# Count groups of a graph kernel's build stage issued in pairs, and a finished tile's tail spread over two steps

## The chip, the cores and the metric

One core of one Trainium2 chip runs the whole program. The metric is the device time of one execution in microseconds (us).

## The reference, cut to what matters

A graph of 6250 nodes and 206250 edges (with self loops) goes through two graph convolutions and then a mixture of experts. The change touches the first convolution.

```python
norm = dis[row] * dis[col]                 # dis = 1/sqrt(degree)
h = z @ W
msg = h[row] * norm[:, None]
z = segment_sum(msg, col, num_segments=n) + b
z = batchnorm(relu(z), g0, bt0)            # statistics over all nodes
...
```

## The kernel before, in words

Nodes are in 49 tiles (NT) of 128. For 39 of them (NN) the sum over edges is a dense product: `build_stage` (L810) makes a matrix of edge counts between the tile's 128 nodes and all nodes, and multiplies it with h, kept in SBUF as a high and a low part (512 columns together). The other ten tiles (NG) are summed by gathers: 36 chunks of 128 edges each, whose rows of h GpSimd fetches by indirect DMA (`gather_load` L775, eight buffers), and which a one-hot matmul adds up in `edge_ps` (`gather_sum` L788). The same counts are stored as bytes for the second convolution.

The loop of the build runs over steps t, and each step over eight places q. In step t the counts of tile t are built and the products of tile t-1 are done, so the stages overlap:

- **VectorE** (L858 to L886) makes two one-hots for group q (`key_onehots` L846, `lo_onehots` L852; four buffers, so it runs up to four groups ahead of TensorE), then the gather one-hots of the place (`gather_onehot` L782). At places 2, 4 and 6 it casts an eighth of tile t-1's counts to bytes (L876). It waits for a byte buffer first (`byte_room` L840): there are four, so the cast of place 4 needs the store of place 0 of the same tile to have landed, and that of place 6 the store of place 2. Then come pieces of tails.
- **TensorE** (L889 to L918) issues for each q eight count matmuls of 98 columns into one of two PSUM buffers (L899), six products of 512 columns (L909; seven at place 7), the gather matmuls of the place (L796), and at some places the transposes of a tail.
- **ScalarE** (L921 to L951) copies each group's counts out of PSUM (L938), and casts the bytes of places 0, 1, 3, 5 and 7 (L947).
- **SP** (L954 to L976) stores the byte pieces in the order of q (L968), and each tile's finished z (L750).
- **GpSimd** issues the gathers in order; gather n waits until chunk n-8 has been summed (L777). It also writes 6.8 MB of zeros at the start (L982).

`chunks_at` (L799) spreads the 36 chunks of one gathered tile over the places of an interval of steps, which begin at t = 1, 5, 9, 13, 17, 20, 24, 28, 32 and 36 and end at 39: eight intervals of four steps, two of three. The first GFREE = 2 places of an interval have no chunk.

The **tail** of a finished tile is a chain over four engines: `stream_low` (L710, ScalarE, the low half scaled), `stream_add` (L719, VectorE, z), `stream_transpose` (L726, TensorE, two transposes), `stream_relu` (L734, ScalarE, two), `stream_stats` (L742, VectorE, two) and `stream_store` (L748, SP). Each of its buffers (`low_t`, `z_t`, `zt_ps`, `zt_t`) exists once, so each link waits also for the tile before it, in the order of `tail_order` (L758). Step t has the tail of tile a = t-2, and at the first step after an interval (t = 5, 9, 13, 17, 20, 24, 28, 32, 36, 39) that of the gathered tile k as well (`edge_tail` L753), ahead of it: its z at place 1, its transposes at place 2.

The second convolution (`product_stage`) uses the same helpers and isn't changed.

Of the kernel before, what the change touches and what calls it, by code (L numbers as in the profile page):

```python
# [23 lines left out]
F32 = mybir.dt.float32  # L24
# [6 lines left out]
ACT = mybir.ActivationFunctionType  # L31
# [355 lines left out]
def wait(engine, sem, value):  # L387

    if not isinstance(value, int) or value > 0:
        engine.wait_ge(sem, value)  # L390
# [351 lines left out]
def stream_stats(dve, t, m, s):  # L742
    dve.wait_ge(s.relu, 2 * (s.place[t] + 1))
    for c in range(2):
        dve.bn_stats(m.stats[:, c, t * 6:(t + 1) * 6], s.zt_t[:, c, 0:LAST if t == NT - 1 else P]).then_inc(s.stats, 1)  # L745
# [7 lines left out]
def edge_tail(t):  # L753

    return NN + GAT.index(t) - 1 if t in GAT[1:] else None
# [40 lines left out]
    pe.matmul(s.edge_ps[:], g.one[n % GONES][:], g.rows[n % GROWS][:].bitcast(F32R), start=False, stop=(c == CHUNKS - 1)).then_inc(s.chunk, 1)  # L796


def chunks_at(t, place):  # L799


    for k in range(NG):
        if GAT[k] <= t < GAT[k + 1]:
            i, places = (t - GAT[k]) * 8 + place - GFREE, (GAT[k + 1] - GAT[k]) * 8 - GFREE
            if i >= 0:
                return range(k * CHUNKS + i * CHUNKS // places, k * CHUNKS + (i + 1) * CHUNKS // places)
    return ()


def build_stage(nc, m):  # L810
# [4 lines left out]
    with ExitStack() as ctx:  # L815
# [40 lines left out]
        with nc.Block() as block:  # L856
            @block.vector
            def _(dve):  # L858
                with when(dve, m, GOOD):
                    dve.tensor_copy(g.ident[:], m.ident[:]).then_inc(g.ident_set, 1)  # L860
                    for t in range(NN + 2):
                        a, k = t - 2, edge_tail(t)
                        for q in range(GROUPS):
                            if t < NN:
                                wait(dve, s_group, t * GROUPS + (q - AHEAD + 1))
                                blocks = slice(t * UNITS + q * 8, t * UNITS + q * 8 + 8)
                                key_onehots(dve, key1[q % AHEAD], m.keyT[:, blocks])
                                lo_onehots(dve, lo1[q % AHEAD], m.loT[:, blocks])
                            for n in chunks_at(t, q):
                                gather_onehot(dve, n, m, g, s)  # L870
                            if 1 <= t <= NN and q in BY_VECTOR:
                                if q == BY_VECTOR[0]:
                                    dve.wait_ge(s_ev, t * GROUPS)
                                byte_room(dve, t - 1, q)
                                first, end = eighth(q)
                                dve.tensor_copy(bytes_[q % BYTES][:, 0:end - first, :], counts[(t - 1) % 2][:, first:end, :].bitcast(F32)).then_inc(s_byte_v, 1)  # L876
                            if q == 1 and k is not None:
                                stream_add(dve, k, m, s)
                            if q == 3 and k is not None:
                                stream_stats(dve, k, m, s)  # L880
                            if q == 5 and a >= 0:
                                if a == 0:
                                    dve.wait_ge(s_zeroed, 16)
                                stream_add(dve, a, m, s)
                            if q == 7 and a >= 0:
                                stream_stats(dve, a, m, s)  # L886

            @block.tensor
            def _(pe):  # L889
                with when(pe, m, GOOD):  # L890
                    for t in range(NN + 2):
                        a, k = t - 2, edge_tail(t)
                        for q in range(GROUPS):
                            if t < NN:
                                pe.wait_ge(s_one, t * (2 * GROUPS) + 2 * (q + 1))
                                wait(pe, s_ev, t * GROUPS + (q - RING + 1))
                                for v in range(2):
                                    for c in range(4):
                                        last = pe.matmul(group_ps[q % RING][:, 4 * v + c, 0:KEYS], lo1[q % AHEAD][:, v, :, c],  # L899
                                                         key1[q % AHEAD][:, 2 * v + c // 2, :, c % 2], start=True, stop=True)  # L900
                                last.then_inc(s_group, 1)
                            if 1 <= t <= NN:
                                first, end = eighth(q)
                                b = t - 1
                                if q == 0:
                                    pe.wait_ge(s_ev, t * GROUPS)
                                    wait(pe, s.z, s.place[b - 2] + 1 if b >= 2 else 0)
                                for h in range(first, end):
                                    last = pe.matmul(sum_ps[b % 2][:], counts[b % 2][:, h, :], m.h[:, h, :, :].rearrange("p a d -> p (a d)"),  # L909
                                                     start=(h == 0), stop=(h == NT - 1))  # L910
                                if end == NT:
                                    last.then_inc(s.sum, 1)
                            for n in chunks_at(t, q):
                                gather_sum(pe, n, m, g, s)
                            if q == 2 and k is not None:
                                stream_transpose(pe, k, m, s)
                            if q == 6 and a >= 0:
                                stream_transpose(pe, a, m, s)  # L918

            @block.scalar  # L920
            def _(act):  # L921
                with when(act, m, GOOD):
                    for t in range(NN + 2):
                        a, k = t - 2, edge_tail(t)
                        for q in range(GROUPS):
                            if q == 0 and k is not None:
                                stream_low(act, k, m, s)
                            if q == 4 and a >= 0:
                                stream_low(act, a, m, s)
                            if t < NN:  # L930
                                r = t % 2
                                if q == 0:
                                    wait(act, s.sum, t - 1)
                                    wait(act, s_byte, (t - 1) * by_scalar)
                                    wait(act, s_byte_v, (t - 1) * len(BY_VECTOR))
                                act.wait_ge(s_group, t * GROUPS + (q + 1))

                                act.activation(counts[r][:, :, q * 16:(q + 1) * 16].rearrange("p h (v d) -> p h v d", d=BD),  # L938
                                               group_ps[q % RING][:, :, 0:KEYS].rearrange("p v (h d) -> p h v d", d=BD),
                                               ACT.Copy).then_inc(s_ev, 1)  # L940
                            if 1 <= t <= NN and q not in BY_VECTOR:
                                r = (t - 1) % 2
                                if q == 0:
                                    act.wait_ge(s_ev, t * GROUPS)
                                byte_room(act, t - 1, q)
                                first, end = eighth(q)
                                act.activation(bytes_[q % BYTES][:, 0:end - first, :], counts[r][:, first:end, :].bitcast(F32), ACT.Copy).then_inc(s_byte, 1)  # L947
                            if q == 2 and k is not None:
                                stream_relu(act, k, m, s)
                            if q == 6 and a >= 0:  # L950
                                stream_relu(act, a, m, s)  # L951

            @block.sync
            def _(sp):  # L954
                sp.wait_ge(m.h_kept, 16 * NB)
                with when(sp, m, GOOD):
                    for t in range(NN + 2):
                        k = edge_tail(t)
                        for q in range(GROUPS):
                            if 1 <= t <= NN:  # L960
# [4 lines left out]
                                else:  # L965
# [1 line left out]
                                first, end = eighth(q)  # L967
                                sp.dma_start(byte_rows[b * P:(b + 1) * P, first * P:end * P],  # L968
                                             bytes_[q % BYTES][:, 0:end - first, :].rearrange("p h n -> p (h n)")).then_inc(s_bst[q % BYTES], 16)
                            if q == 3 and k is not None:  # L970
                                stream_store(sp, k, m, s)
                            if q == 7 and t >= 2:
                                stream_store(sp, t - 2, m, s)
                    sp.wait_ge(s.store, 16 * NT)
                    for r in range(BYTES):
                        sp.wait_ge(s_bst[r], 16 * NN * GROUPS // BYTES)  # L976
# [1274 lines left out]
```

## Time and profile before

| | us |
|---|---|
| median of 3 runs | 2190.34 (2185.36 to 2191.42) |
| the profiled execution | 2190.08 |
| its span | 2188.3 |
| TensorE busy | 1883.8 (86%) |
| GpSimd, VectorE, ScalarE busy | 1288.8, 1179.3, 963.3 |
| L909 products of the build, 1911 | 521.7, 409 ns each |
| L899 count matmuls, 2496 | 181.7 |
| L796 gather matmuls of the build, 360 | 129.6 |

The build stage runs from 157 to 873 us. Matmuls are pipelined: one starts well before the end that the profile gives for the last, so it is the distance from start to start that counts. Busy times of an engine are shares of the whole span; what bounds one stage is read from rows of that stage.

### The profile page before, as it was taken

Reading aid. Unit: us, or ns where it says so; the run is one execution under the profiler, and the core shown is the slowest. Engines: PE = TensorE matmul, PEld = TensorE weight load, DVE = VectorE, ACT = ScalarE, POOL = GpSimd, SP = SyncE. Lnnn points to the kernel's source line nnn. Section 1 sums busy time; section 2 is a strip of 40 time slices with the busy share of each in tenths; the row PEclk is TensorE's granted clock in tenths of the full one; section 3 lists DMA queues with packets and bytes.
Section 4 is the critical chain, followed back from the end, with each engine's and each line's share of the span. In section 5 each row is a group of like instructions: output and inputs, shape, how many; then the busy total and the mean of one; then the engine's idle time right before and its main releaser. Section 6 shows DMA issues by size and latency. Waiting matters only on the chain. (4 is left out here: it accounts for less than half of the span.)

```text
span 2188.3 us, 37236 instructions
## 1 busy us (share of the span) xinstructions
PE 1883.8 (86%) x11530; PEld 1555.7 (71%) x11530; DVE 1179.3 (54%) x3302; ACT 963.3 (44%) x1748; POOL 1288.8 (59%) x1119
## 2 busy tenths in 40 slices
PE   1588999999999999779999999995627999999940
PEld 1466777777777777568887788884527999999940
DVE  6766767777777775533334333333665333333348
ACT  0365666666666665632222222223613444444434
POOL 5464556667565654037777777773432666666634
PEclk9988999999999999899999999997958999999975
DMA  4477666667666665767777777775977888888868
GB/s 99 131 276 251 186 190 189 191 195 212 189 193 187 184 189 172 271 245 246 246 246 249 246 255 250 246 224 164 267 227 165 217 208 214 216 208 214 214 168 256
DMA packets 270249, 464.62 MB, mean 212 GB/s; under 512 B 37870, under 2 KB 170508, under 8 KB 269924
## 3 DMA queue, kind: packets, MB, share of 16 engines
q0 software_dynamic: 82976, 229.58, 41.4%
q1 hardware_dynamic: 186908, 231.78, 31.6%
q8 instruction: 101, 1.65, 0.3%
q10 hardware_dynamic: 168, 0.83, 0.2%
q14 instruction: 96, 0.79, 0.1%
HBM read 356.61 MB, written 111.88 MB: 214 GB/s over the span
## 5 line engine op out<-in xcount | busy, mean ns | idle before, releaser
L778 POOL DMA_INDIRECT edge_rows_b<-h_rows,edge_src x360 | 431.6, 1199 | 263.3 <-PE edge_sum_ps_b L796 216.2
L778 POOL DMA_INDIRECT edge_rows_p<-h_rows,edge_src x360 | 396.8, 1102 | 237.6 <-DMA h_rows<-h 90.1
L909 PE MATMUL sum_ps_b<-h,counts 128*128 128x512 f32 x1911 | 521.7, 409 | 0.0
L1425 PE MATMUL sum_ps_p<-h,wide 128*128 128x512 f32 x1911 | 487.8, 393 | 11.1 <-DVE wide L1339 11.1
L1425 PEld LDWEIGHTS sum_ps_p<-h,wide 128*128 128x128 f32 x1911 | 356.2, 188 | 84.1 <-DVE wide L1339 11.5
L909 PEld LDWEIGHTS sum_ps_b<-h,counts 128*128 128x128 f32 x1911 | 338.1, 190 | 57.6
L938 ACT ACTIVATE counts<-group_ps 128x784 fp32r<-128x784 f32 x312 | 257.7, 826 | 205.0 <-PE group_ps L899 204.0
L1953 POOL DMA_INDIRECT moe_sums<-ye,slot_target x114 | 181.5, 1592 | 93.7 <-DVE ye L2026 92.8
L1990 PE MATMUL ye_ps<-ew,hidT 128*128 x912 | 215.6, 379 | 0.0
L852 DVE TENSOR_TENSOR lo_onehot<-iota,loT 128x1024 bf16<-128x1024 f16 x312 | 212.9, 682 | 0.0
L899 PEld LDWEIGHTS group_ps<-key_onehot,lo_onehot 128*128 128x128 bf16 x2496 | 142.4, 116 | 87.0 <-issue 34.6
L899 PE MATMUL group_ps<-key_onehot,lo_onehot 128*128 128x98 bf16 x2496 | 181.7, 216 | 9.4 <-DVE key_onehot L846 5.9
L1990 PEld LDWEIGHTS ye_ps<-ew,hidT 128*128 128x128 f32 x912 | 164.7, 191 | 17.7
L846 DVE TENSOR_TENSOR key_onehot<-key_table,keyT 128x784 bf16<-128x784 f16 x312 | 173.7, 558 | 3.7 <-PE group_ps L899 3.7
L1942 POOL DMA_INDIRECT xe<-token_rows,slot_source x114 | 112.1, 984 | 95.6 <-POOLq L383 46.8
L947 ACT ACTIVATE count_bytes<-counts 128x768 uint8<-128x768 f32 (+1 forms) x195 | 167.6, 860 | 0.0
L2026 DVE SCALAR_TENSOR_TENSOR ye<-ye_ps,token_weight,ye 128x256 f32<-128x256 f32 x114 | 55.1, 484 | 200.6 <-PE ye_ps L1990 198.9
L739 ACT ACTIVATE zt_p<-zt_ps_p,b_sb 128x128 f32<-128x128 f32 x98 | 30.6, 363 | 291.9 <-PE zt_ps_p L730 290.5
L745 DVE BATCH_NORM_STATS2 z_stats<-zt_p 128x6 f32<-128x128 f32 (+1 forms) x98 | 23.8, 285 | 243.9 <-ACT zt_p L739 243.9
L796 PE MATMUL edge_sum_ps_p<-edge_rows_p,edge_onehot_p 128*128 128x512 f32 x360 | 131.5, 394 | 5.9 <-DMA edge_rows_p<-h_rows,edge_src 5.3
L796 PE MATMUL edge_sum_ps_b<-edge_rows_b,edge_onehot_b 128*128 128x512 f32 x360 | 129.6, 394 | 6.5 <-DMA edge_rows_b<-h_rows,edge_src 6.5
L1977 PE MATMUL hidT_second_ps<-xeT,expert_w 128*128 128x128 f32 x912 | 121.3, 276 | 0.0
(289 smaller groups left out, 2671.7 us busy)
## 6 DMA issues: line engine op xcount, KB each, us to landing
expert_w<-in_L_ffn_w SPq DMA_DIRECT2D x114, 512.0 KB, 4.3
bytes_in<-counts SPq DMA_DIRECT2D x39, 784.0 KB, 7.2
counts<-count_bytes SPq DMA_DIRECT2D x273, 96.0 KB
h_rows<-h SPq DMA_DIRECT2D x48, 512.0 KB, 4.2
y_parts<-moe_sums SPq DMA_DIRECT2D x48, 256.0 KB, 3.4
ew<-in_L_ffn_w SPq DMA_DIRECT2D x4, 2048.0 KB, 19.7
moe_sums<-z_b POOLq DMA_DIRECT2D x1, 6784.0 KB, 24.2
z_t<-zt_b SPq DMA_DIRECT2D x49, 128.0 KB
```

Of the source, the lines that this page charges most:

```text
L778: pool.indirect_dma_start(out=g.rows[n % GROWS][:], out_offset=None, in_=m.hrows, in_offset=bass.IndirectOffsetOnAxis(ap=m.edge_src[:, k, ...
L796: pe.matmul(s.edge_ps[:], g.one[n % GONES][:], g.rows[n % GROWS][:].bitcast(F32R), start=False, stop=(c == CHUNKS - 1)).then_inc(s.chunk, 1)
L846: dve.tensor_tensor(out[:], m.iota2[:].unsqueeze(1).to_broadcast([P, 4, KEYS, 2]), column.rearrange("p (g c) -> p g c", g=4).unsqueeze(2). ...
L852: dve.tensor_tensor(out[:], m.iota4[:].unsqueeze(1).to_broadcast([P, 2, P, 4]), column.rearrange("p (g c) -> p g c", g=2).unsqueeze(2).to_ ...
L899: last = pe.matmul(group_ps[q % RING][:, 4 * v + c, 0:KEYS], lo1[q % AHEAD][:, v, :, c], key1[q % AHEAD][:, 2 * v + c // 2, :, c % 2], sta ...
L909: last = pe.matmul(sum_ps[b % 2][:], counts[b % 2][:, h, :], m.h[:, h, :, :].rearrange("p a d -> p (a d)"), start=(h == 0), stop=(h == NT ...
L938: act.activation(counts[r][:, :, q * 16:(q + 1) * 16].rearrange("p h (v d) -> p h v d", d=BD), group_ps[q % RING][:, :, 0:KEYS].rearrange( ...
L947: act.activation(bytes_[q % BYTES][:, 0:end - first, :], counts[r][:, first:end, :].bitcast(F32), ACT.Copy).then_inc(s_byte, 1)
L1425: last = pe.matmul(sum_ps[t % 2][:], counts[t % 2][:, h, :], m.h[:, h, :, :].rearrange("p a d -> p (a d)"), start=(h == 0), stop=(h == NT ...
L1953: pool.indirect_dma_start(out=m.acc, out_offset=bass.IndirectOffsetOnAxis(ap=m.target[:, a:a + 1], axis=0), in_=ye[a % YE][:], in_offset=N ...
L1977: last = pe.matmul(hps[c // 2][a % 2][:, c % 2 * P:(c % 2 + 1) * P], w1[a % WE][:, k, c * P:(c + 1) * P], xT[a % 2][:, k, :], start=(k == ...
L1990: last = pe.matmul(yps[a % 2][:, 0:D], hT[a % 2][:, k, :], m.ew2[k][:, bass.ds(e, 1), :].rearrange("p o f -> p (o f)"), start=(k == 0), st ...
```

## The change

TensorE issues the groups of two places one after the other (16 count matmuls), then the products of both places (12 or 13), then their gather matmuls. ScalarE copies both groups out, then does tail pieces, then its byte casts. The gathers of the build leave four places free instead of two; the second convolution keeps two. A tile's tail is spread over two steps: tile a = t-2 has its low half after pair 2's evictions, z at place 7 and transposes after pair 6; its ReLU follows in the next step at pair 0, its statistics there at place 5, and its store at place 3. The gathered tile k has its low half at pair 0 (after the ReLU of tile t-3), z at place 5, transposes after pair 2, ReLU at pair 4, its store at place 7 and its statistics at place 1 of the next step. The loops have one step more. VectorE's one-hots and casts and SP's byte stores keep their places.

```diff
-def chunks_at(t, place):
+def chunks_at(t, place, free=GFREE):
...
-            i, places = (t - GAT[k]) * 8 + place - GFREE, (GAT[k + 1] - GAT[k]) * 8 - GFREE
+            i, places = (t - GAT[k]) * 8 + place - free, (GAT[k + 1] - GAT[k]) * 8 - free
...
 # VectorE
-                            for n in chunks_at(t, q):
+                            for n in chunks_at(t, q, 4):
                                 gather_onehot(dve, n, m, g, s)
...
-                            if q == 1 and k is not None:
+                            if q == 1 and was is not None:
+                                stream_stats(dve, was, m, s)
+                            if q == 5 and a >= 1:
+                                stream_stats(dve, a - 1, m, s)
+                            if q == 5 and k is not None:
                                 stream_add(dve, k, m, s)
-                            if q == 3 and k is not None:
-                                stream_stats(dve, k, m, s)
-                            if q == 5 and a >= 0:
+                            if q == 7 and 0 <= a < NN:
                                 if a == 0:
                                     dve.wait_ge(s_zeroed, 16)
                                 stream_add(dve, a, m, s)
-                            if q == 7 and a >= 0:
-                                stream_stats(dve, a, m, s)
 # TensorE
+                        for pair in range(0, GROUPS, 2):
+                            for q in (pair, pair + 1):
+                                if t < NN:
+                                    pe.wait_ge(s_one, t * (2 * GROUPS) + 2 * (q + 1))
+                                    wait(pe, s_ev, t * GROUPS + (q - RING + 1))
...
+                            if 0 <= b < NN:
+                                first, end = eighth(pair)[0], eighth(pair + 1)[1]
...
+                            for q in (pair, pair + 1):
+                                for n in chunks_at(t, q, 4):
+                                    gather_sum(pe, n, m, g, s)
-                            if q == 2 and k is not None:
+                            if pair == 2 and k is not None:
                                 stream_transpose(pe, k, m, s)
-                            if q == 6 and a >= 0:
+                            if pair == 6 and 0 <= a < NN:
                                 stream_transpose(pe, a, m, s)
 # ScalarE
+                        for pair in range(0, GROUPS, 2):
...
+                                for q in (pair, pair + 1):
+                                    act.wait_ge(s_group, t * GROUPS + (q + 1))
...
+                            if pair == 0 and a >= 1:
+                                stream_relu(act, a - 1, m, s)
+                            if pair == 0 and k is not None:
+                                stream_low(act, k, m, s)
+                            if pair == 2 and 0 <= a < NN:
+                                stream_low(act, a, m, s)
+                            if pair == 4 and k is not None:
                                 stream_relu(act, k, m, s)
-                            if q == 6 and a >= 0:
-                                stream_relu(act, a, m, s)
+                            for q in (pair, pair + 1):
+                                if 1 <= t <= NN and q not in BY_VECTOR:
...
 # SP
-                            if q == 3 and k is not None:
-                                stream_store(sp, k, m, s)
-                            if q == 7 and t >= 2:
-                                stream_store(sp, t - 2, m, s)
+                            if q == 3 and t >= 3:
+                                stream_store(sp, t - 3, m, s)
+                            if q == 7 and k is not None:
+                                stream_store(sp, k, m, s)
```

(`was = edge_tail(t - 1)`; every `range(NN + 2)` becomes `range(NN + 3)`.)

## Rows read from the trace of the kernel before

**Rows 1.** Windows: length; busy (x) of PE, PEld, DVE, ACT, POOL; clock, DMA share, GB/s.

```profile
179.40:186.10 6.70, 3.85 (x15) 3.09 (x16) 3.68 (x10) 1.55 (x2) 0.97 (x1) 0.50 0.92 340
186.20:870.00 683.80, 681.96 (x4749) 528.53 (x4748) 487.08 (x1202) 434.92 (x636) 420.04 (x351) 1.00 0.66 190
...
1226.70:1236.00 9.30, 7.60 (x34) 5.93 (x33) 4.98 (x13) 3.58 (x5) 7.47 (x7) 1.00 0.88 302
```

**Rows 2.** Timeline, TensorE: start us, length us, instruction, count.

```profile
503.93 0.58 PE L899 MATMUL group_ps<-key_onehot,lo_onehot 128*128 128x98 bf16 x8
504.32 0.48 PE L909 MATMUL sum_ps_b<-h,counts 128*128 128x512 f32 x1
...
858.91 4.35 PE L909 MATMUL sum_ps_b<-h,counts 128*128 128x512 f32 x18
```

**Rows 3.** Waits from 186 to 871 us (total, times, longest), and timeline around one.

```profile
PEld group_ps L899 <- DVE lo_onehot L852: 29.8, 82, 0.7
...
256.74 0.40 PE L796 MATMUL edge_sum_ps_b<-edge_rows_b,edge_onehot_b 128*128 128x512 f32 x1
...
257.37 0.58 PE L899 MATMUL group_ps<-key_onehot,lo_onehot 128*128 128x98 bf16 x8 [0.23 <-DVE lo_onehot L852]
```

**Rows 4.** Timeline of the stage's first product step (in brackets: idle before, releaser).

```profile
168.31 0.82 ACT L938 ACTIVATE counts<-group_ps 128x784 fp32r<-128x784 f32 x1 [0.25 <-PE group_ps L899]
...
169.03 0.84 ACT L947 ACTIVATE count_bytes<-counts 128x768 uint8<-128x768 f32 x1
...
169.89 0.34 SPq L968 DMA_DIRECT2D counts<-count_bytes  x1
...
177.84 0.56 DVE L876 CAST count_bytes<-counts 128x768 uint8<-128x768 f32 x1 [5.10 <-DMA counts<-count_bytes]
...
182.25 0.77 PE L796 MATMUL edge_sum_ps_b<-edge_rows_b,edge_onehot_b 128*128 128x512 f32 x1 [6.54 <-DMA edge_rows_b<-h_rows,edge_src]
```

**Rows 5.** Timeline in an interval of three steps, and the page's DMA issues.

```profile
469.00 0.95 POOL L778 DMA_INDIRECT edge_rows_b<-h_rows,edge_src  x1 [3.82 <-PE edge_sum_ps_b L796]
...
511.44 1.47 POOL L778 DMA_INDIRECT edge_rows_b<-h_rows,edge_src  x1 [0.30 <-issue]
...
517.40 0.62 PE L796 MATMUL edge_sum_ps_b<-edge_rows_b,edge_onehot_b 128*128 128x512 f32 x2
...
h_rows<-h SPq DMA_DIRECT2D x48, 512.0 KB, 4.2
```

**Rows 6.** Timeline, ScalarE: an eviction, a ReLU pair, a low part and what follows it.

```profile
504.54 0.82 ACT L938 ACTIVATE counts<-group_ps 128x784 fp32r<-128x784 f32 x1 [0.79 <-PE group_ps L899]
...
515.51 0.62 ACT L739 ACTIVATE zt_b<-zt_ps_b,b_sb 128x128 f32<-128x128 f32 x2 [1.29 <-PE zt_ps_b L730]
...
859.11 0.47 ACT L716 ACTIVATE low_b<-edge_sum_ps_b,dis 128x256 f32<-128x256 f32 x1 [0.36 <-PE edge_sum_ps_b L796]
...
859.48 1.57 ACT L947 ACTIVATE count_bytes<-counts 128x768 uint8<-128x768 f32 x2
```

**Rows 7.** Timeline: VectorE, and a store of place 0 with the cast behind it.

```profile
179.40 0.28 DVE L785 TENSOR_SCALAR edge_onehot_b<-iota,edge_dst 128x128 fp32r<-128x128 f16 x1
...
197.55 0.32 SPq L968 DMA_DIRECT2D counts<-count_bytes  x1
...
200.38 0.56 DVE L876 CAST count_bytes<-counts 128x768 uint8<-128x768 f32 x1 [2.66 <-DMA counts<-count_bytes]
...
516.17 0.49 DVE L745 BATCH_NORM_STATS2 z_stats<-zt_b 128x6 f32<-128x128 f32 x2 [3.69 <-ACT zt_b L739]
```

**Rows 8.** Timeline of the stage's last tail.

```profile
871.17 2.90 SPq L750 DMA_DIRECT2D z_t<-zt_b  x2
871.46 0.48 DVE L722 SCALAR_TENSOR_TENSOR z_b<-sum_ps_b,dis,low_b 128x256 f32<-128x256 f32 x1 [1.00 <-ACT low_b L716]
872.00 0.44 PE L730 MATMUL zt_ps_b<-ident,z_b 128*128 128x128 f32 x2 [1.08 <-DVE z_b L722]
873.08 0.62 ACT L739 ACTIVATE zt_b<-zt_ps_b,b_sb 128x128 f32<-128x128 f32 x2 [1.65 <-DMA z_t<-zt_b]
```

More of the change, by code:

```diff
@@ L860, in _ @@
                     dve.tensor_copy(g.ident[:], m.ident[:]).then_inc(g.ident_set, 1)
-                    for t in range(NN + 2):
-                        a, k = t - 2, edge_tail(t)
+                    for t in range(NN + 3):
+                        a, k, was = t - 2, edge_tail(t), edge_tail(t - 1)
                         for q in range(GROUPS):
@@ L890, in _ @@
                 with when(pe, m, GOOD):
[L891 to L905, printed above, removed]
+                    for t in range(NN + 3):
+                        a, b, k = t - 2, t - 1, edge_tail(t)
+                        for pair in range(0, GROUPS, 2):
[3 more added lines that the diff above has]
+                                    wait(pe, s_ev, t * GROUPS + (q - RING + 1))
+                                    for v in range(2):
+                                        for c in range(4):
+                                            last = pe.matmul(group_ps[q % RING][:, 4 * v + c, 0:KEYS], lo1[q % AHEAD][:, v, :, c],
+                                                             key1[q % AHEAD][:, 2 * v + c // 2, :, c % 2], start=True, stop=True)
+                                    last.then_inc(s_group, 1)
+                            if 0 <= b < NN:
+                                first, end = eighth(pair)[0], eighth(pair + 1)[1]
+                                if pair == 0:
                                     pe.wait_ge(s_ev, t * GROUPS)
@@ L912, in _ @@
                                     last.then_inc(s.sum, 1)
-                            for n in chunks_at(t, q):
-                                gather_sum(pe, n, m, g, s)
-                            if q == 2 and k is not None:
+                            for q in (pair, pair + 1):
+                                for n in chunks_at(t, q, 4):
+                                    gather_sum(pe, n, m, g, s)
+                            if pair == 2 and k is not None:
                                 stream_transpose(pe, k, m, s)
-                            if q == 6 and a >= 0:
+                            if pair == 6 and 0 <= a < NN:
                                 stream_transpose(pe, a, m, s)
@@ L922, in _ @@
                 with when(act, m, GOOD):
-                    for t in range(NN + 2):
+                    for t in range(NN + 3):
                         a, k = t - 2, edge_tail(t)
[L925 to L929, printed above, removed]
+                        for pair in range(0, GROUPS, 2):
                             if t < NN:
                                 r = t % 2
-                                if q == 0:
+                                if pair == 0:
                                     wait(act, s.sum, t - 1)
@@ L935, in _ @@
                                     wait(act, s_byte_v, (t - 1) * len(BY_VECTOR))
[L936 to L947, printed above, removed]
@@ L948, in _ @@
-                            if q == 2 and k is not None:
-                                stream_relu(act, k, m, s)
-                            if q == 6 and a >= 0:
-                                stream_relu(act, a, m, s)
+                                for q in (pair, pair + 1):
+                                    act.wait_ge(s_group, t * GROUPS + (q + 1))
+                                    act.activation(counts[r][:, :, q * 16:(q + 1) * 16].rearrange("p h (v d) -> p h v d", d=BD),
+                                                   group_ps[q % RING][:, :, 0:KEYS].rearrange("p v (h d) -> p h v d", d=BD),
+                                                   ACT.Copy).then_inc(s_ev, 1)
@@ new lines, in _ @@
+                            if pair == 0 and a >= 1:
[5 more added lines that the diff above has]
+                            if pair == 4 and k is not None:
+                                stream_relu(act, k, m, s)
+                            for q in (pair, pair + 1):
+                                if 1 <= t <= NN and q not in BY_VECTOR:
+                                    r = (t - 1) % 2
+                                    if q == 0:
+                                        act.wait_ge(s_ev, t * GROUPS)
+                                    byte_room(act, t - 1, q)
+                                    first, end = eighth(q)
+                                    act.activation(bytes_[q % BYTES][:, 0:end - first, :], counts[r][:, first:end, :].bitcast(F32), ACT.Copy).then_inc(s_byte, 1)
@@ L956, in _ @@
                 with when(sp, m, GOOD):
-                    for t in range(NN + 2):
+                    for t in range(NN + 3):
                         k = edge_tail(t)
```

## The prediction

> **What bounds the kernel now.** The change lies in the build stage, and I read the windows by stage first. From 186.2 to 870.0 us TensorE is busy 681.96 of 683.80 us at a granted clock of 1.00, which is the 2.4 GHz level, while VectorE, ScalarE and GpSimd have slack [rows 1]. So a saving counts there only if it shortens TensorE's own queue, and a new wait costs its full length if TensorE is what waits. ScalarE, VectorE and the stores can matter only through such a wait.
>
> Next, the timeline of TensorE. A count group starts at 503.93 and the first product behind it at 504.32, so eight count matmuls occupy 0.39. That first product lasts 0.48, where eighteen products in a row take 4.35, (4.35 - 0.39) / 17 = 0.233 apart, each lasting about 0.39 [rows 2]. **A change from count matmuls to products costs 0.09.** The reader is to see it in the first product behind a group, not in an idle time.
>
> Third, the waits. TensorE's weight load before a group is put down to VectorE's lo one-hots 82 times, 29.8 us. Most of the 0.27 each is the ordinary gap behind a long product's load; what exceeds it is real. The clearest case: a gather matmul starts at 256.74 and the group behind it at 257.37, 0.63 instead of 0.23, because VectorE had waited for a transpose before its one-hots [rows 3]. This comes once in a four-step interval at 0.4 (7 times); at most step ends 0.16 is lost in the same way (some 27), and some 8 more lose 0.19: together 2.8 + 4.3 + 1.5, less what rounding makes of it, near 7 us.
>
> Fourth, the first step. TensorE idles 6.54 until the first gathered rows land at 182.25, and for 179.4 to 186.1 the clock is then 0.50, the 1.2 GHz level [rows 1, 4].
>
> **The change, part by part.**
>
> *Pairs of groups.* Half of the changes between kinds go: 4 per step in the 38 steps that have groups and products, 152 x 0.09 = **-13.7**. The count matmuls themselves keep their number and spacing.
>
> *VectorE's late one-hots.* z's sum and statistics of a tile move one step or some places away from the transpose that they waited for, so the 7 us of rows 3 go: **-7** (between -4 and -8; VectorE is busy 71% of the stretch).
>
> *First gathers later.* They move from place 2 to behind the products of places 4 and 5: 18 products (4.2) and three groups (1.2) come ahead of the wait of 6.54, which could shrink by 5.4. But VectorE idles 5.10 ahead of its cast of place 4 at 177.84, for the store of place 0 issued at 169.89, 7.95 earlier under the traffic of the start [rows 4]. That store now also stands behind the second eviction, some 1.2 later, and the one-hots of place 5 come 1.56 behind the cast: 177.84 + 1.2 + 1.56 = 180.6. TensorE waits for them instead, and its 12 products then end near 183.6, 1.4 after the rows have landed. I take **-4.5** (0 to -6.5).
>
> *Tighter gathers.* Each of ten intervals has 36 chunks; four places instead of two are free of them. In the eight intervals of four steps the rows are many us early. In the two of three steps 36 chunks fall on 20 places, at pair ends: from the first chunk to the last TensorE would need nine stretches of 16 count matmuls and 12 products, 9 x 3.66, and 35 gather matmuls, 8.1, with transposes and 13th products about 42 us. GpSimd issued 28 gathers between 469.00 and 511.44 while these steps lasted, one per 1.57 [rows 5]. So the last comes 0.7 + 27 x 1.57 = 43 after the first chunk and lands later by some 4.2, the time a 512 KB store of h took; its time is bounded above by 6.2, since the gather of 511.44 was used at 517.63, behind the one of 517.40, without a wait. That is 3 to 7 us late; I take 4, twice: **+8** (0 to 14). The cover is gone only in these two intervals.
>
> *The edge tile's transposes.* These decide. At a step that begins an interval (t = 5, 9, 13, 17, 20, 24, 28, 32, 36: nine of them) tile k has its low part at ScalarE's pair 0 behind both evictions and the ReLU of tile t-3, its sum on VectorE at place 5, its transposes on TensorE after pair 2. No chunk lies in the first four places of such a step, so TensorE arrives early. A pair of stretches: 0.39 + 0.40 for 16 count matmuls, 0.32 + 11 x 0.233 = 2.88 for 12 products, 3.66; after two, 7.3 us from the first count matmul [rows 2].
> VectorE is not free for that sum: its cast at place 4 writes the byte buffer of place 0 and waits for that buffer's store. The chain from the first count matmul: eviction starts at 0.61 [rows 2, 6], the second 0.72 later (as 168.31 to 169.03 [rows 4]), the ReLU another 0.72 later, 0.62 of ReLU, 0.37 of low part [rows 6], then the byte cast, whose start stands 0.86 before its store [rows 4]: issue at 3.90. Before the change it is 0.61 + 0.72 + 0.86 = 2.2, and harmless, because the sum stands at place 1. Landing takes 2.83 (issued 197.55, cast released at 200.38 [rows 7]). Then cast and both one-hots, 1.56 (177.84 to 179.40), a gather one-hot 0.28, two statistics 0.49, and from z's start to the transposes 0.54 [rows 4, 7, 8]: 3.90 + 2.83 + 2.87 = 9.6. TensorE waits 9.6 - 7.3 = 2.3 at nine steps: **+20.5**. The landing is bounded by 1.91 below (z's store of 871.17, released 873.08 [rows 8]) and by 7.95 above [rows 4]; the first gives 1.4 a step, 12 us. I take 2.83 because it is the same store in the steady stage; the upper end belongs to the zeroing of the start and is no price for nine steps, yet 3.7 would make it 28.
> ScalarE also queues here: the low part of the next tile, at pair 2, needs the buffer that this sum frees, so ScalarE stands until 9.1 with evictions 4 and 5 behind it; TensorE's next groups need evictions 2 and 3 only, which are done. SP's stores of places 3 and 4 are late too, and read again a step later.
>
> A page speaks on the landing: the Trainium skill, "DMA: Bandwidth & Descriptors", section "Latency and other measured facts", says that the memory round trip dominates a transfer's fixed cost and shrinks when HBM is less loaded. By it the store would fall nearer the 1.91, since the gathers pause at interval starts, and the sum would be 8 lower.
>
> *Ends.* ScalarE and VectorE reach the last step's tile k late for the same reason, about 0.6; and the second last tile's ReLU now stands between the last product and the last low part: 0.62, with its store ahead of the last ReLU another 0.2: **+1.4**. One more loop pass is empty otherwise. Groups of places 5 and 7 that VectorE reaches late in a step with a slow store: **+0.5**. The rest costs nothing: instructions are the same in number, ScalarE (64% busy) and SP cover their new order.
>
> Sum: -13.7 - 7 - 4.5 + 8 + 20.5 + 1.4 + 0.5 = +5.2. The profiled execution took 2190.08 for a span of 2188.3, and the median is 2190.34; both give about **2195**.
>
> **The rivals.** What this kernel's measurement can tell from no change is about 0.3%, 6.6 us: 2183.8 to 2196.9.
>
> *A. The sum as it stands*: the new wait takes back what pairs save. 2195, own range 2188 to 2201; over its middle, 2188 to 2196.9, it counts as no change.
>
> *B. Slower: the transposes' wait is long enough to matter more than the pairs.* Place: after pair 2 of the nine steps. Price: 9 us for each us of landing time. It decides from a landing of 3.0 on (a wait of 2.5). At 3.7 the time is 2203; if TensorE's clock also fell in these waits, and the next 3 us of work went at 1.2 GHz, 9 x 1.5 = 14 more, 2210 to 2217. For a fall: the idle 6.54 was followed by 0.50 [rows 1, 4]. Against: around a wait of 1.7 in the product stage (TensorE busy 7.60 of 9.30) the clock stayed 1.00 [rows 1].
>
> *C. Faster: VectorE passes the cast in time*, because the landing is 1.9 or the order on VectorE has slack that I misread, and gathers keep up. Without the 20.5, 2175; with 12 for it and no late gathers, 2178 to 2181. For it: GpSimd pauses at those steps, so stores have the DMA engines more to themselves. Against: the chain is written into the waits, and even the least landing leaves 1.4.
>
> *D. Slower: pairing saves nothing.* If the 0.09 belonged to each group's data and not to the change of kind, the sum is 13.7 higher, 2209. Rows 2 speak against it: only the first product is long.
> The Trainium skill, "TensorE: Matmul & The Clock Gate", section "Step-by-step: what each phase is for", has the rule behind D: TensorE pulls weight loads ahead of running matmuls, so a change of operands would cost nothing. The trace does not agree at this place, by that 0.09.
>
> **Chances.** A as far as 2196.9: 0.42; the upper part of A with B: 0.33; C: 0.20; D: 0.05. So faster 0.20, same 0.42, slower 0.38. The likeliest case gives 2195. The range is 2178 (C with a short landing) to 2211 (B with half a clock loss, and D); less than 2 in 10 lies outside.
>
> **What would show it.** Right: the gap from one kind to the other halves in number (152 long first products instead of 304); nine idle times of TensorE of 1.4 to 3 us before the transposes of the edge tile, ended by z's sum, VectorE's cast before them released by the DMA of counts; waits for edge rows of 2 to 5 us before 518 and before 860; the first wait near 178 to 183 now short. Wrong: no such idle at the nine steps, or the granted clock below 1.00 between 190 and 870, or GpSimd well below 1.57 per gather.

## The result, and the profile after

The changed kernel took 2216.66 us in the median of three runs (2205.66 to 2220.61), against 2190.34 before: a ratio of 1.0103, interval 1.0057 to 1.0150. In a later set of six runs, beside eleven of the kernel before on one chip, it took 2204.45 against 2191.23: 1.0061, interval 1.0046 to 1.0075. Both intervals lie above 1, so the kernel became slower, by 0.6 to 1.0%; the forecast was 2195, within the 0.3% that it counted as no change. The first set's median lies above its range, 2178 to 2211, and that of the later set inside it. The profiled execution of the first set is its slowest, 2220.61 us with a span of 2218.8.

The windows of the build stage come first, to be read against [rows 1]:

```profile
186.00:897.00 711.00, 679.97 (x4706) 551.69 (x4704) 490.50 (x1203) 415.61 (x631) 428.42 (x352) 0.97 0.63 183
252.00:258.60 6.60, 5.96 (x28) 5.03 (x29) 6.60 (x18) 4.11 (x7) 0.00 (x0) 0.50 0.17 53
327.20:330.30 3.10, 3.10 (x21) 2.75 (x22) 3.10 (x9) 2.68 (x4) 0.00 (x0) 0.50 0.13 37
...
477.30:480.50 3.20, 3.20 (x20) 2.72 (x19) 3.20 (x10) 2.37 (x4) 0.00 (x0) 0.50 0.30 102
528.60:535.10 6.50, 5.54 (x28) 4.63 (x28) 1.36 (x3) 3.56 (x7) 4.98 (x6) 0.50 0.73 200
```

TensorE is no longer busy throughout: 679.97 of 711.00. And its granted clock is 0.50 (the 1.2 GHz level) in nine stretches, of which four stand above. Eight follow an interval's start, at t = 5, 9, 13, 17, 24, 28, 32 and 36. The one at 528.6 follows a wait for gathered rows.

The timeline of one such start, t = 5, from its first count matmul on:

```profile
242.32 0.94 PE L900 MATMUL group_ps<-key_onehot,lo_onehot 128*128 128x98 bf16 x16
...
245.27 1.60 ACT L953 ACTIVATE count_bytes<-counts 128x768 uint8<-128x768 f32 x2
...
246.16 1.53 SPq L970 DMA_DIRECT2D counts<-count_bytes  x3
...
249.97 0.56 DVE L876 CAST count_bytes<-counts 128x768 uint8<-128x768 f32 x1 [5.63 <-DMA counts<-count_bytes]
...
252.12 0.47 DVE L722 SCALAR_TENSOR_TENSOR z_b<-edge_sum_ps_b,dis,low_b 128x256 f32<-128x256 f32 x1
...
252.64 0.69 PE L730 MATMUL zt_ps_b<-ident,z_b 128*128 128x128 f32 x2 [2.86 <-DVE z_b L722]
252.68 0.47 ACT L716 ACTIVATE low_b<-sum_ps_b,dis 128x256 f32<-128x256 f32 x1 [4.38 <-DVE z_b L722]
...
253.12 1.51 PE L900 MATMUL group_ps<-key_onehot,lo_onehot 128*128 128x98 bf16 x16
254.42 4.98 PE L909 MATMUL sum_ps_b<-h,counts 128*128 128x512 f32 x12
```

The chain is to be read from the top: the store of place 0 is issued at 246.16, 3.84 after the first count matmul; the cast of place 4 starts when it has landed, 3.81 later, after VectorE stood 5.63; the one-hots and the statistics follow; then z, and TensorE, idle for 2.86, starts the transposes. Behind them twelve products take 4.98 us instead of about 3.04: the clock has fallen.

The waits from 186 to 897 us (total, times, longest):

```profile
DVE count_bytes L876 <- DMA counts<-count_bytes: 176.9, 42, 7.1
...
PE zt_ps_b L730 <- DVE z_b L722: 24.1, 9, 4.3
PE edge_sum_ps_b L796 <- DMA edge_rows_b<-h_rows,edge_src: 5.5, 4, 3.1
```

And three places of TensorE's timeline, the first step, the first product behind a group, and the late rows of the short interval:

```profile
181.29 0.58 PE L900 MATMUL group_ps<-key_onehot,lo_onehot 128*128 128x98 bf16 x8 [2.76 <-DVE lo_onehot L852]
...
260.71 0.48 PE L909 MATMUL sum_ps_b<-h,counts 128*128 128x512 f32 x1
...
528.08 0.53 PE L796 MATMUL edge_sum_ps_b<-edge_rows_b,edge_onehot_b 128*128 128x512 f32 x1 [3.07 <-DMA edge_rows_b<-h_rows,edge_src]
```

The wait of 6.54 for the first rows is now one of 2.76 for the one-hots of place 5; the first product keeps its 0.48; the rows are late near the end of the interval of three steps.

### The profile page after: what moved, and what is told of

Read it like the earlier page. It is cut to its first block and busy times, and to the rows that moved or that the text cites. A ratio compares the mean times of both kernels' runs of the same rounds, so it can differ in the third digit from the quotient of the medians.

```text
span 2218.8 us, 37236 instructions
## 1 busy us (share of the span) xinstructions
PE 1884.9 (85%) x11530; PEld 1582.5 (71%) x11530; DVE 1180.9 (53%) x3302; ACT 946.4 (43%) x1748; POOL 1296.6 (58%) x1119
## 5 line engine op out<-in xcount | busy, mean ns | idle before, releaser
L778 POOL DMA_INDIRECT edge_rows_b<-h_rows,edge_src x360 | 439.3, 1220 | 283.3 <-PE edge_sum_ps_b L796 208.0
L909 PE MATMUL sum_ps_b<-h,counts 128*128 128x512 f32 x1911 | 495.7, 409 | 0.0
L909 PEld LDWEIGHTS sum_ps_b<-h,counts 128*128 128x128 f32 x1911 | 358.4, 194 | 74.6
L935 ACT ACTIVATE counts<-group_ps 128x784 fp32r<-128x784 f32 x312 | 241.4, 825 | 257.5 <-PE group_ps L900 256.6
L900 PE MATMUL group_ps<-key_onehot,lo_onehot 128*128 128x98 bf16 x2496 | 158.5, 218 | 11.7 <-DVE key_onehot L846 5.9
L876 DVE CAST count_bytes<-counts 128x768 uint8<-128x768 f32 x117 | 67.4, 576 | 188.3 <-DMA counts<-count_bytes 184.6
L1979 PE MATMUL hidT_first_ps<-xeT,expert_w 128*128 128x128 f32 x912 | 121.9, 277 | 0.0
```

The source lines that it names most:

```text
L778: pool.indirect_dma_start(out=g.rows[n % GROWS][:], out_offset=None, in_=m.hrows, in_offset=bass.IndirectOffsetOnAxis(ap=m.edge_src[:, k, ...
L1979: last = pe.matmul(hps[c // 2][a % 2][:, c % 2 * P:(c % 2 + 1) * P], w1[a % WE][:, k, c * P:(c + 1) * P], xT[a % 2][:, k, :], start=(k == ...
```

## The experiments

For each profile I give the time from the first product of the build to its last (starts of L909), since the rest of the program moves by some us from execution to execution. It is 702.4 us before (168.1 to 870.5) and 727.8 after (169.8 to 897.6). Medians of the kernel before beside these runs were 2190.5 to 2191.2.

| run | products | median us | ratio (interval) |
|---|---|---|---|
| changed, first set | 727.8 | 2216.66 | 1.0103 (1.0057 to 1.0150) |
| changed, again | 711.2 | 2204.45 | 1.0061 (1.0046 to 1.0075) |
| 1: z at place 3 | 695.1 | 2190.70 | 0.9991 (0.9978 to 1.0004) |
| 2: bytes first | 704.3 | 2194.38 | 1.0018 (1.0004 to 1.0033) |
| 3: fill, 20 | 709.0 | 2204.02 | 1.0063 (1.0043 to 1.0083) |
| 4: z at 3, groups singly | 706.3 | 2197.75 | 1.0030 (1.0015 to 1.0045) |
| 5: z at 3, bytes first | 689.5 | 2178.23 | 0.9938 (0.9924 to 0.9951) |
| 6: the same, two free places | 676.8 | 2169.93 | 0.9910 (0.9896 to 0.9924) |
| 7: before, four free places | 703.0 | 2190.34 | 0.9999 (0.9987 to 1.0012) |
| 8: pairs with the old tails | 895.0 | 2382.97 | 1.0877 (1.0852 to 1.0903) |
| 9: fill, 26 | 714.1 | 2206.71 | 1.0074 (1.0058 to 1.0090) |

**1. z of tile k ahead of the cast.**

```diff
-                            if q == 5 and k is not None:
+                            if q == 3 and k is not None:
                                 stream_add(dve, k, m, s)
```

> The changed kernel, with one line moved: z of the gathered tile k is summed by VectorE at place 3 and no longer at place 5, so ahead of the byte cast that waits for a store. Theory (the wait of TensorE for the transposes of tile k, and the fall of its clock in it, are the loss): the idle times of 2.4 to 4.3 us before those transposes go, the clock stays at 1.00 through the build, and the nine long steps (about 22 us) come down to about 17.7, some 40 us less: 2171 to 2180, faster than the kernel before. Rival (late gathers and pairs are the loss, the wait is only where it shows): the lost time comes up at another wait in the same steps, and the time stays above 2200.

The waits before the transposes went, but for the last tile's, and so did the clock's falls at interval starts. The one stretch at 1.2 GHz left, at 514.4, follows late rows. The products took 33 us less than in the first profile, but 16 less than in the repetition of the changed kernel (below). The median is that of the kernel before, not 2171 to 2180. That forecast had counted 40 us off the first profile, the slowest execution; and behind the same cast stand the one-hots of place 5, for which TensorE now waits 9.3 us.

```profile
PE group_ps L900 <- DVE lo_onehot L852: 9.3, 10, 1.4
...
319.52 0.56 DVE L876 CAST count_bytes<-counts 128x768 uint8<-128x768 f32 x1 [2.65 <-DMA counts<-count_bytes]
...
321.21 0.58 PE L900 MATMUL group_ps<-key_onehot,lo_onehot 128*128 128x98 bf16 x8 [1.14 <-DVE lo_onehot L852]
```

**2. The store earlier, z where it was.** At pair 0 ScalarE's two byte casts go ahead of the ReLU and the low part:

```diff
+                            for q in (pair, pair + 1):
+                                if pair == 0 and 1 <= t <= NN and q not in BY_VECTOR:
+                                    act.activation(bytes_[q % BYTES]...).then_inc(s_byte, 1)
                             if pair == 0 and a >= 1:
                                 stream_relu(act, a - 1, m, s)
```

> The changed kernel, but at pair 0 ScalarE casts the bytes of places 0 and 1 before the ReLU and the low part. The store of place 0 is issued about 0.9 us earlier at the nine interval starts, and 0.5 earlier elsewhere; z stays at place 5. Theory (the chain store of place 0, cast of place 4, z of tile k, transposes): each of the nine waits is 0.9 us shorter, near 1.9 instead of 2.8, 8 us in all, and the time after them at 1.2 GHz gets less or stays: 2195 to 2209. Rival (z is late because the low part is late on ScalarE): the low part is now 1.5 us later, so the waits don't shrink, and the time is 2215 or more.

TensorE's waits for z at the nine starts fell from 24.1 to 15.9 us:

```profile
PE zt_ps_b L730 <- DVE z_b L722: 15.9, 9, 2.6
```

That is 8.2 less, as the store's 0.9 predicts (5.3 less than in the repetition of the changed kernel, where the stores landed sooner); the low part, though later, didn't hold z up. The stretches at 1.2 GHz were three. The median is just below the 2195 to 2209 expected; against the later measurement of the changed kernel (2204.45) the gain is 10 us.

**3. and 9. Filling the wait.**

```diff
                             if pair == 2 and k is not None:
+                                if t < NN:
+                                    wait(pe, s.relu, 2 * s.place[k])
+                                    for _ in range(20):
+                                        pe.matmul(zt_ps[:, D:2 * D], m.h[:, 0, 0, 0:P], m.h[:, 1, 0, :], start=True, stop=True)
                                 stream_transpose(pe, k, m, s)
```

> The changed kernel, with 20 matmuls of 256 columns (about 2.3 us) ahead of the transposes of tile k at the nine interval starts, into the unused half of the transposes' PSUM bank; nothing reads them. Theory (the idle TensorE is what lets the clock fall): the transposes start when they did, the clock stays at 1.00 in most of the nine places, and only the share of the clock goes, 13 to 18 us: 2199 to 2205. Rival (the clock falls for another reason, or the matmuls delay the transposes): the clock falls as before and the time stays at 2215 to 2220.

> The fill with 26 matmuls of 256 columns (about 2.8 us) instead of 20. Theory (idle time makes the clock fall): no stretch at 1.2 GHz at the nine interval starts, and 12 to 18 us less than the changed kernel: 2196 to 2206. Rival (the clock fell by chance, or the first fill gained by something else): the time stays within 5 us of the changed kernel.

> The changed kernel itself, unedited, beside the fill on one chip, so that the clock's share is told by two intervals from the same runs: 2205 to 2220, the long waits and the clock at 1.2 GHz at eight or nine interval starts as in its first profile.

The repetition came out just below its expected 2205 to 2220. None of the interval starts fell to 1.2 GHz with the fill; the one stretch in the second, at 519.6, follows 2.94 us without rows:

```profile
186.00:876.70 690.70, 683.03 (x4882) 559.78 (x4881) 487.00 (x1198) 414.59 (x631) 434.62 (x352) 1.00 0.65 188
```

That is the window over the build with 20 matmuls. Against the first set, 2216.66, it would look like a gain of 13. But beside the repetition on one chip there is none: 2206.71 with the fill of 26, 2204.45 without, where I had expected 12 to 18 less. The rival, within 5 us of the changed kernel, is what came. The profile of the repetition has the reason:

```profile
327.80:675.80 348.00, 331.02 (x2370) 267.86 (x2369) 246.37 (x605) 208.10 (x317) 222.55 (x180) 1.00 0.66 189
676.00:679.20 3.20, 3.20 (x12) 2.52 (x10) 3.20 (x9) 1.62 (x3) 0.00 (x0) 0.50 0.33 106
```

In this execution the clock fell at two interval starts, not at eight or nine, and stayed at 1.00 at the others, though the waits were nearly the same:

```profile
PE zt_ps_b L730 <- DVE z_b L722: 21.2, 9, 3.0
...
PE edge_sum_ps_b L796 <- DMA edge_rows_b<-h_rows,edge_src: 5.1, 6, 1.5
```

21.2 and 5.1 us of waits here, 24.1 and 5.5 in the first profile, with products over 711.2 and 727.8 us. Of the 16.6 between them the waits make 3.3; the other 13.3 stand against nine falls in one and two in the other, about 1.9 us a fall, an estimate that puts the whole rest down to the clock. And 26 matmuls last 3.11 us (319.90 to 323.01), longer than each of the nine waits of the repetition (1.4 to 3.0), so a fill can cost as much as it gives back. That the fill is what kept the clock up isn't shown: without it only two of nine starts fell in one execution.

```profile
319.90 3.27 PE L920 MATMUL zt_ps_b<-h 128*128 128x256 f32 x26
323.01 0.38 PE L730 MATMUL zt_ps_b<-ident,z_b 128*128 128x128 f32 x2
```

**4. What pairs save.** Experiment 1 with each group ahead of its own six products:

```diff
-                            if 0 <= b < NN:
-                                first, end = eighth(pair)[0], eighth(pair + 1)[1]
+                                if 0 <= b < NN:
+                                    first, end = eighth(q)
```

> The kernel with z at place 3, but TensorE issues the groups one at a time again, each before the products of its own place; gathers and tails stay as they are there. Theory (a change from count matmuls to products costs 0.09 us): 152 changes more, 14 us slower than with pairs, and the first product after a group is long in all of 304 places. Rival (pairing saves nothing by itself): within 3 us of the version with pairs.

```profile
231.61 0.58 PE L900 MATMUL group_ps<-key_onehot,lo_onehot 128*128 128x98 bf16 x8
232.01 1.65 PE L909 MATMUL sum_ps_b<-h,counts 128*128 128x512 f32 x6
233.50 0.57 PE L900 MATMUL group_ps<-key_onehot,lo_onehot 128*128 128x98 bf16 x8
233.90 1.64 PE L909 MATMUL sum_ps_b<-h,counts 128*128 128x512 f32 x6
235.37 0.63 PE L796 MATMUL edge_sum_ps_b<-edge_rows_b,edge_onehot_b 128*128 128x512 f32 x2
```

Two groups and twelve products take 235.37 - 231.61 = 3.76 singly. In experiment 6 sixteen count matmuls and thirteen products take 328.78 - 324.88 = 3.90, less one product of 0.23 is 3.67. That is 0.09 a pair, as taken, 13.7 over 152. In the medians pairs gain 7 us, neither the 14 of the theory nor the 3 or less of the rival: in experiment 1 TensorE waits 9.3 us for late one-hots, with single groups 2.3.

**5. and 6. Both edits, then the free places.** The last changes `chunks_at(t, q, 4)` to `chunks_at(t, q, 4 if t < GAT[1] else 2)`.

> Both edits together: z of tile k at VectorE's place 3, and ScalarE casts the bytes of places 0 and 1 ahead of ReLU and low part. With z at place 3 alone, TensorE still waits 1.0 to 1.5 us at most interval starts for the one-hots of place 5, which stand behind the same cast of place 4. Theory (all of it is the one store): the store comes 0.9 us earlier there, the second groups wait 0.3 us or not at all, and the nine steps come from 17.9 on average to near 17.2: the build stage about 7 us shorter than with z at place 3 alone, 2181 to 2187. Rival (VectorE is simply short of time there): the nine steps stay near 17.9.

> The kernel of the run before in this list, and two places free of gather matmuls instead of four in all intervals but the first. Theory (in the two intervals of three steps GpSimd's gathers come too late for 20 places at pair ends): with 22 places the waits for edge rows there shrink from 3 to 6 us in all to 1 to 3, the 24 us step 19 comes under 21, and the time falls by 4 to 7 us: 2175 to 2182. Rival (pairs themselves make them late: chunks are summed in bursts at pair ends): the waits stay, and the time with them.

Together the edits give 2178.23, 12 less than the kernel before and better than either (2181 to 2187 was expected), for the reason expected: TensorE's waits for lo one-hots fall from 9.3 to 3.8. Two free places gain 8 more, where 4 to 7 were expected: the waits for edge rows fall from 6.0 us in seven waits to one of 1.1, and those for one-hots from 3.8 to 0.3. 2169.93 is 0.9% below the kernel before. Its window over the build reads like rows 1 again:

```profile
186.00:848.00 662.00, 660.48 (x4724) 539.32 (x4723) 488.23 (x1207) 415.11 (x631) 439.15 (x352) 1.00 0.69 198
...
324.88 0.96 PE L900 MATMUL group_ps<-key_onehot,lo_onehot 128*128 128x98 bf16 x16
325.66 3.28 PE L909 MATMUL sum_ps_b<-h,counts 128*128 128x512 f32 x13
328.78 0.86 PE L796 MATMUL edge_sum_ps_b<-edge_rows_b,edge_onehot_b 128*128 128x512 f32 x3
```

**7. Four free places alone**, in the kernel before (both calls of `chunks_at` in the build get 4):

> The kernel before with one part of the change alone: four places of each interval free of gathers instead of two; groups singly and tails as before. Theory (the first wait for rows shrinks by about 5 us, and in the intervals of three steps gathers get late by 0 to 3 us, less than with pairs since the steps are longer and chunks not in bursts): 2183 to 2190, the build stage 2 to 6 us shorter. Rival (the free places cost more than they bring): slower than 2192.

```profile
178.91 0.76 PE L796 MATMUL edge_sum_ps_b<-edge_rows_b,edge_onehot_b 128*128 128x512 f32 x1 [3.34 <-DMA edge_rows_b<-h_rows,edge_src]
...
853.01 0.47 PE L796 MATMUL edge_sum_ps_b<-edge_rows_b,edge_onehot_b 128*128 128x512 f32 x1 [0.81 <-DMA edge_rows_b<-h_rows,edge_src]
```

The first wait falls from 6.54 to 3.34. Rows are late at the ends of the short intervals already with single groups, by 1.5 us in three waits, and TensorE's waits for lo one-hots grow from 1.6 to 4.2 us. These take back the 3.2, and the total stays, where 2183 to 2190 was expected.

**8. Pairs without the spread tails.** z at places 1 and 5, statistics at 3 and 7, low parts, ReLUs and stores as in the kernel before, pairs and four free places kept:

> The changed kernel with the tails back where the kernel before has them (z, ReLU and statistics of a tile in one step, statistics at places 3 and 7), groups in pairs, four free places. Theory (the spread tails are what pairs need: with transposes after a pair, VectorE's statistics at place 7 wait for them, and the one-hots of the next pair stand behind): each of 38 steps waits 2 to 3 us at its start for two groups' one-hots, and the clock falls in part of them: 2270 to 2350. Rival (the spread was not needed): within 10 us of the changed kernel.

```profile
205.82 0.38 PE L730 MATMUL zt_ps_b<-ident,z_b 128*128 128x128 f32 x2
...
206.24 0.62 ACT L739 ACTIVATE zt_b<-zt_ps_b,b_sb 128x128 f32<-128x128 f32 x2 [2.03 <-PE zt_ps_b L730]
...
206.89 0.48 DVE L745 BATCH_NORM_STATS2 z_stats<-zt_b 128x6 f32<-128x128 f32 x2 [6.02 <-ACT zt_b L739]
...
208.50 0.58 PE L900 MATMUL group_ps<-key_onehot,lo_onehot 128*128 128x98 bf16 x8 [2.30 <-DVE lo_onehot L852]
...
209.78 0.84 PE L900 MATMUL group_ps<-key_onehot,lo_onehot 128*128 128x98 bf16 x8 [0.70 <-DVE lo_onehot L852]
```

2382.97, more than expected. Transposes at the end of a step, ReLU, statistics and only then the one-hots of the next pair: TensorE waits 2.3 and 0.7 us at this step and much the same at the others, 138.2 us in 90 waits, and the clock's mean over the build is 0.91 (0.97 in the first profile of the changed kernel). So pairs need the spread tails here.

## Why the prediction was wrong, by its own steps

**The wait for the edge tile's transposes: right in mechanism, near in size.** Place, chain and number were as worked out, nine waits ended by z with the counts' store ahead. The 20.5 stand against 21.2 us of idle time in the repetition and 24.1 in the first profile. The store was issued 3.85 after the step's first count matmul (3.90 taken). Its landing was taken too short: 3.3 to 5.2 at the nine starts of the first profile (mean 3.79) and 2.4 to 4.0 in the repetition (mean 3.26), where 2.83 was taken. Part of that was luck: the links behind the landing took 0.2 less than the 2.87 taken, TensorE arrived 0.2 later than the 7.3, and at t = 20 of the first profile, 2.0 later still, it waited only 0.80. The Trainium skill, "DMA: Bandwidth & Descriptors", section "Latency and other measured facts", has the fixed cost shrink with the load of HBM; by that rule the pause of the gathers would have brought the landing towards 1.91. None of these 18 landings came under 2.36, and here the measurement decides.

**The clock: the step that failed.** The sum had no term for it. Rival B had it, only together with a landing of 3.7, at 1.5 us a wait, for 3 us of work at 1.2 GHz. Those 3 us were an assumption; [rows 1] have 6.70 us at 0.50 around the wait of 6.54. One window around a wait of 1.70 was read as evidence against a fall. The prediction had named a granted clock below 1.00 between 190 and 870 as a sign that it was wrong, and the first profile has it in nine stretches. At 1.9 us a fall this is about 17 us there and 4 in the repetition. It is most of what lies between 2195 and 2216.66, and less than half of what lies between 2195 and 2204. With a mean landing of 3.79 B's condition was there, and its own 2210 to 2217 held; the forecast's range ended at 2211 because it counted only half of B's loss by the clock.
The Trainium skill, "TensorE: Matmul & The Clock Gate", section "HAM oscillation — how this bites in real kernels", tells of a kernel in which TensorE waits for data in each tile, 3 to 5 us each time, and starts anew at the lower clock each time. The first profile agrees in kind at eight of nine starts, behind waits of 2.4 to 3.0 us and one of 4.3; the repetition at two, where the waits were 1.4 to 3.0.

**Pairs: right** at 0.09 a change. Rival D isn't borne out: the first product behind a group keeps its 0.48, and there are 152 of them instead of 304.

**Late one-hots: over-sized.** 7 us were taken as gone. Between experiments 7 and 4, which differ in the tails (z at place 3) and in gathering behind two places, products took 3.3 us more, not less. But in experiment 4 TensorE waited 5.3 us for rows, in 7 only 1.5, and one stretch there ran at 1.2 GHz:

```profile
517.30:523.90 6.60, 6.11 (x28) 4.80 (x29) 0.00 (x0) 1.68 (x3) 4.88 (x6) 0.50 0.75 217
```

Without those 3.8 and about 3.3 (half of 6.6) the tails saved about 4, an estimate. And new waits at place 5 took the old ones' place: 9.3 us in experiment 1, 1.3 in the repetition, where the prediction had 0.5. The term was mis-sized and its successor missed: I had the cast of place 4 in view for z, and hardly for the one-hots.

**First gathers: right.** The wait of 6.54 became one of 2.76 ended by the one-hots, as described: 3.8 saved, 4.5 taken. **Tighter gathers: right in place, too large in size.** 8 were taken; TensorE waited 5.5 us for rows in the first profile and 5.1 in the repetition, in the two short intervals. Experiment 6 takes two of the four free places back after the first interval and gains 8.3 in the median, where the waits for rows are 4.9 shorter and those for one-hots 3.5.

**Ends: short by half.** From the last product of the build to the first matmul of the next stage it was 16.0 us before and 18.7 in the repetition: 2.7 more, where 1.4 was taken. The last tile but one had its ReLU held for the store of the tile before, while ScalarE idled 2.40 us, and the last low part stood behind it, as in the first profile:

```profile
897.82 0.38 PE L730 MATMUL zt_ps_b<-ident,z_b 128*128 128x128 f32 x2
...
900.09 0.63 ACT L739 ACTIVATE zt_b<-zt_ps_b,b_sb 128x128 f32<-128x128 f32 x2 [2.40 <-DMA z_t<-zt_b]
```

**All terms together.** In the repetition the products took 8.8 us more than before. TensorE's waits in them grew from 8.1 to 30.3 us, and the rest fell from 694.3 to 680.9. That is 13.4 less in spite of two falls, so pairs and one-hots together saved about 17 of the 20.7 taken.

What stays open: why the clock falls after some waits of the same length and not after others. Only the slowest run of the first set was profiled. Its three runs, 2220.61, 2216.66 and 2205.66 us, had mean granted clocks of 0.937, 0.940 and 0.943 over the whole program. By an estimate from these means and the spans the last ran some 29 us less at 1.2 GHz than the first, and half of it is about the 15 us between them. In the repetition two runs at 0.941 took 2202.26 and 2204.75, no longer than those at 0.944. So the clock fits the first set's spread, but where in the program each unprofiled run lost it isn't shown.

## What to carry to other kernels

When a step is moved past others on an in-order engine, write down what each of those waits for, a store's landing too: one wait at place 4 held a sum that had to be at place 3, and moving one line was worth 14 us in the medians. On an engine that was never idle, a new wait has a second price in the clock behind it, and in these runs it varied from one execution to the next; so compare such kernels in many runs side by side before naming a gain. A regrouping that saves little per change can still be right: with its two new waits and its late gathers mended it gave 0.9%.

## What the runs showed of the hardware that was not expected

The first product behind a group takes 0.48 instead of 0.39 us whether 8 or 16 count matmuls stand before it. The clock level after a wait isn't a function of the wait's length alone: in the repetition a wait of 3.04 us (t = 24) left it at 1.00 and one of 1.96 (t = 9) did not. In experiment 2 it was 0.50 from 321.7, behind a wait of 1.8 us, and stayed at 1.00 behind one of 2.6 us at t = 17:

```profile
321.70:325.00 3.30, 3.30 (x10) 2.52 (x9) 3.30 (x10) 1.64 (x5) 0.00 (x0) 0.50 0.30 99
325.20:594.60 269.40, 259.84 (x1857) 210.17 (x1856) 193.20 (x476) 162.22 (x247) 175.22 (x144) 1.00 0.67 194
```
